# Moving the second gate computation and the row stores to the first attention body

**Profiler page.** One profiled execution on the slowest core, in us unless ns is written; L12 is line 12 of the kernel. 1 busy time (PEld: TensorE's weight loads), 2 busy tenths in 40 slices (PEclk: granted clock), 3 DMA queues, 4 the chain that ended last, 5 costly groups with the idle time before them and its releaser, 6 DMA issues. The chain is left out here.

```text
span 595.9 us, 10615 instructions
## 1 busy us (share of the span) xinstructions
PE 484.4 (81%) x3498; PEld 352.4 (59%) x3499; DVE 368.0 (62%) x903; ACT 285.0 (48%) x409; POOL 174.6 (29%) x182
## 2 busy tenths in 40 slices
PE   3846978898899789987435299999999899999980
PEld 3343323244344433423335289999999899999980
DVE  2497386669936993685849355737575375665440
ACT  1243769776886697784000143535353345353320
POOL 1006000000000000200000316647766466667642
PEclk9955989998999999988655589999999899999996
DMA  8350000000010011401032226565666365745432
GB/s 283 114 142 1 2 1 1 1 0 2 11 62 0 2 37 35 142 6 66 1 91 91 55 72 180 100 169 102 171 145 131 74 149 131 176 93 102 72 61 27
DMA packets 33239, 46.20 MB, mean 78 GB/s; under 512 B 5556, under 2 KB 24756, under 8 KB 33208
## 3 DMA queue, kind: packets, MB, share of 16 engines
q0 software_dynamic: 11936, 22.50, 18.5%
q1 hardware_dynamic: 21272, 23.30, 12.3%
HBM read 32.86 MB, written 12.93 MB: 77 GB/s over the span
## 5 line engine op out<-in xcount | busy, mean ns | idle before, releaser
L511 ACT ACTIVATE probs<-psS 128x1024 f32<-128x1024 f32 x128 | 123.9, 1023 | 16.6 <-PE psS L1157 16.5
L1336 PE MATMUL psS<-hs_hi,w_hi 128*128 128x256 f32 x400 | 115.5, 289 | 7.3 <-issue 3.9
L1336 PE MATMUL psS<-hs_lo,w_hi 128*128 128x256 f32 x400 | 114.3, 286 | 0.0
L1336 PE MATMUL psS<-hs_hi,w_lo 128*128 128x256 f32 x400 | 114.2, 286 | 0.0
L403 POOL DMA_INDIRECT out<-y_sel,idx_out x50 | 86.7, 1734 | 43.6 <-DVE y_sel L1041 31.9
L1336 PEld LDWEIGHTS psS<-hs_hi,w_hi 128*128 128x128 f32 x400 | 77.5, 194 | 9.1 <-issue 9.1
L1157 PE MATMUL psS<-qT,kT 96*128 96x512 bf16 x256 | 71.4, 391 | 11.4 <-ACT probs L511 9.6
L1336 PEld LDWEIGHTS psS<-hs_lo,w_hi 128*128 128x128 f32 x400 | 77.5, 194 | 0.0
L1336 PEld LDWEIGHTS psS<-hs_hi,w_lo 128*128 128x128 f32 x400 | 77.4, 194 | 0.0
L1266 PE MATMUL psY<-probs,v_aug 128*32 128x512 f32 x512 | 70.8, 626 | 0.0
L390 POOL DMA_INDIRECT h_sel<-h_rows,idx_in x50 | 52.2, 1043 | 41.0 <-PE psM L1322 17.4
(11 more groups left out here) (184 smaller groups left out, 813.1 us busy)
## 6 DMA issues: line engine op xcount, KB each, us to landing
w_in<-gateT SPq DMA_DIRECT2D x8, 512.0 KB
w_in<-upT SPq DMA_DIRECT2D x8, 512.0 KB, 4.1
w_in<-downT SPq DMA_DIRECT2D x8, 512.0 KB, 4.5
x_all<-x SPq DMA_DIRECT2D x4, 512.0 KB, 8.5
mod_rows<-mod_table SPq DMA_DIRECT2D x4, 512.0 KB, 6.9
h_rows<-h_nat SPq DMA_DIRECT2D x4, 512.0 KB, 3.1
out<-x_all SPq DMA_DIRECT2D x4, 512.0 KB, 3.9
h_rows<-mod_rows POOLq DMA_DIRECT2D x4, 512.0 KB
```

The lines of the kernel that those rows point to most:

```text
L511: act.activation(probs[:, gk % 4, 2 * pair:2 * pair + 2, :], psS[:, pair, :, :], ACT.Exp, scale=ATT_SCALE).then_inc(probs_done, 1)
L1336: mm = pe.matmul(ps[:, i * SW:(i + 1) * SW], w, v[:, k, :], start=at == 0, stop=at == 3 * KC - 1)
```

**Timings so far.**

- time, median of three: 597.59 us
- time of the profiled execution, and its span: 597.59 us, 595.9 us
- TensorE (PE) busy: 484.4 us, 81%
- VectorE (DVE) busy: 368.0 us, 62%
- ScalarE (ACT) busy: 285.0 us, 48%
- GpSimd (POOL) busy: 174.6 us, 29%
- mean granted TensorE clock: 0.902 of full

**Reference program.**

```python
mod = (_silu(L0_c) @ L0_wmod).reshape(L0_c.shape[0], 6, 1, -1)
sa, ca, ga, sb, cb, gb = (mod[:, i] for i in range(6))
ga = (2 * (ga >= 0) - 1) * jnp.maximum(jnp.abs(ga), 0.25)
gb = (2 * (gb >= 0) - 1) * jnp.maximum(jnp.abs(gb), 0.25)
h = _layernorm(x) * (1 + ca) + sa
x = x + ga * attention(h)
h = _layernorm(x) * (1 + cb) + sb
x = x + gb * experts(h)          # top-p weights over 8 experts
```

**Change tried.** The second gate computation moves from body 3 to the end of body 0, right behind the first; its scratch tiles are now `xhat` and `h_nat`, not `qkv` and `xhat`. GpSimd waits for the gates before its first reciprocal root, stores the rows, and then takes all four roots in one loop.

```diff
@@ GpSimd
             pool.wait_ge(consts, NCONST)
-            def root(b):
-                pool.wait_ge(ln_eps, b + 1)
-                pool.tensor_tensor(rstd[:, :], var_eps[:, :], minus_half[:, 0:TT], ALU.pow).then_inc(ln_rstd, 1)
-
-            for b in range(B - 2):
-                root(b)
             pool.wait_ge(modr_done, 3)
             for b in range(B):
                 pool.dma_start(h_rows[b * N:(b + 1) * N, C + E:ROW].rearrange("(t p) c -> p t c", p=P),
                                mod_rows[:, B + b:B + b + 1, :].broadcast_to([P, TT, C])).then_inc(scattered, 16)
-            for b in range(B - 2, B):
-                root(b)
+            with pool.Fori(0, B) as b:
+
+                pool.wait_ge(ln_eps, b + 1)
+                pool.tensor_tensor(rstd[:, :], var_eps[:, :], minus_half[:, 0:TT], ALU.pow).then_inc(ln_rstd, 1)
@@ VectorE, body
-                if not begin:
-
-                    dve.wait_ge(lo_done, 2 * B * TT + 1)
-                    dve.wait_ge(v_done, 2 * B * TT + 1)
-                    dve.wait_ge(xT_ps, B * KC)
-                    modulate_gates(1, qkv[:, :, 0:C], xhat[:, :, :])
@@ VectorE, end of body 0
                     modulate_gates(0, xhat[:, :, :], h_nat[:, :, :])
+                    dve.wait_ge(modr_done, 1)
+                    modulate_gates(1, xhat[:, :, :], h_nat[:, :, :])
                     dve.tensor_scalar(mod_rows[:, SCALE_ROW:, :], mod_rows[:, SCALE_ROW:, :], 1.0, None,
                                       ALU.add).then_inc(modr_done, 1)
-                    dve.wait_ge(modr_done, 2)
+                    dve.wait_ge(modr_done, 3)
```

**Forecast.** It took TensorE, waiting at the end of body 0 for VectorE's normalised input, as the bound: 597.6 + 3.8 = 601.4 us, plus a little for the clock, predicted 601.9 us, range 599.0 to 605.5.

**Effect.** Change in run time: +0.87%.

| | before | after |
|---|---|---|
| median | 597.25 us (19 runs) | 602.26 us (19 runs) |
| lowest to highest | 593.82 to 600.88 | 598.13 to 605.58 |
| ratio after / before | | 1.0087, 95% interval 1.0064 to 1.0109 |
| profiled execution, span | 595.9 us | 602.7 us |
| TensorE (PE) busy | 484.4 us, 81% | 487.2 us, 81% |

The change costs 0.87%, or 5.2 us of 597.25 (3.8 to 6.5 by the interval). The busy times barely tell: with the same instructions VectorE's sum grew by 1.0 us and TensorE's by 2.8 us. The place has to be read in the timeline.

A forecast was written before the change was run, and what follows sets the result against it.

The forecast's parts named there:

- clock term: Matmuls behind TensorE's longer idle time: a little for a lower clock, added to 601.4 us; 601.9 us predicted.
- TensorE is waiting for VectorE at the end of body 0, so there is no slack.: End of body 0: TensorE already idles 2.45 us before its transposes, so VectorE's gate work is on the path.
- TensorE was expected to run nearly without a gap from there on: TensorE after the transposes: nearly no gaps, so nothing makes up the longer idle time.
- The second gate set costs 3.8 us there.: VectorE, end of body 0: four more gate operations lengthen TensorE's idle time by 3.8 us, to about 6.3 us.
- Nothing comes back in body 3.: VectorE, last body: removing 3.7 us ahead of the yT copy gains nothing, as VectorE waits 2.64 us for TensorE anyway.
- The early stores and the loop of roots cost next to nothing: GpSimd: nothing waits for the row stores, moved some 120 us earlier; the loop costs a few tenths at most.
- the case that the longer hole brings TensorE to its lower level: Behind the hole, TensorE's lower clock for 3 to 4 us of dense work: 604.5 us, about one chance in four.

**Why the prediction was right, with the clock term under-rated.**

The forecast was 601.9 us (599.0 to 605.5), within 1% but slower as the likeliest case. Measured: 602.26 us, ratio 1.0087 (1.0064 to 1.0109), from 597.25 us. **The main cause is the place of four VectorE operations: they were put ahead of the normalisation for which TensorE was already waiting.** The same kernel with these four moved behind that normalisation, into a wait of VectorE's own, and the stores and the loop left early, takes 596.59 us, ratio 1.0000 (0.9975 to 1.0025).

Step by step:

- *TensorE is waiting for VectorE at the end of body 0, so there is no slack.* Right. Its idle time ahead of the transposes was 2.45 us before the change and 6.50 after it. TensorE was expected to run nearly without a gap from there on. It does stand still further on, 2.07 us ahead of 137.93 and 1.50 us ahead of 157.31 us before the change, but these waits for VectorE stayed as long (2.09 and 1.49 us), so they absorbed nothing.
- *The second gate set costs 3.8 us there.* Right: 3.84 us from the first operation of the first set to that of the second (107.89 to 111.73). The hole grew by 0.2 us more, because the four normalisations took 1.59 us in place of 1.38 while GpSimd issued the row stores (one of the four took 0.63 us, the others 0.41); with the stores issued about 90 us later they took 1.37 again. That didn't show in the total: 602.04 us, ratio 1.0096 (1.0072 to 1.0121). The Trainium skill, page "SBUF — State Buffer", section "Who interferes with whom", says that VectorE and GpSimd contend for a shared port pair, held exclusively for an instruction. The 1.59 against 1.37 us agree with it in sign, though no run here tells that port from another cause.
- *Nothing comes back in body 3.* Right. VectorE's 3.7 us there became waiting for TensorE: from one turned block to the next it took 9.50 us before the change and 9.51 after it. With unused operations of the same size put back the next turned block came at 251.70 us, without them at 251.66.
- *The early stores and the loop of roots cost next to nothing.* Right: with GpSimd's program as before the loss stayed (602.04 us, ratio 1.0096). The last normalisation of the second layer norm waited 1.12 us for its root in both kernels.
- *The clock: "a little" in the sum, 3 us with one chance in four.* This is the term that was mis-sized. The sum gave the clock 0.5 us (601.9 against 601.4), and the case that the longer hole brings TensorE to its lower level got one chance in four. The lower clock behind the large hole was there in each of the three profiled executions that had it unfilled, and cost 2.67, 1.64 and 2.19 us between the transposes and the first projection, mean 2.2. It was taken out alone by giving TensorE matmuls to run in the hole: the clock stayed at 1.00 and the kernel took 599.37 us, ratio 1.0042 (1.0013 to 1.0071), so about 2.7 us of the 5.2 came back. Over all recorded executions the mean granted clock was 0.894 for the changed kernel (20) and 0.903 for the filled one (12); this mean counts idle time too, so it gives a direction and no price. That the total came out within 0.4 us of the forecast is partly luck: the clock behind the hole cost less than the 3 us allowed for that case, and the small hole of 2.45 us isn't free of it either. It cost 0 in one profile and 1.32 us in another, which the change no longer pays. An estimate from these rows: 3.8 for the gates, 2.2 - 0.7 for the clock, 0.2 for the normalisations, 5.5 us; 5.2 were measured. From the first gate operation to the first projection it took 11.69 us before, 13.01 with the second set behind the normalisation, 15.75 with the hole filled, and 17.18, 17.94 and 18.42 with it open.

In the changed kernel the granted clock was at 0.50 from 115 to 118 us, while TensorE stood idle, and stayed there through the first work behind, to 124 us; from 124 to 127 us it was 0.94. The Trainium skill, "TensorE: Matmul & The Clock Gate", section "What's actually happening", puts it so: "the default state is throttled, and activity releases the throttle." The trace agrees: 0.50 from 118 to 124 us behind the hole, and 1.00 there when the hole was filled with matmuls.

What stays open: the profiled execution after the change is 6.8 us longer than that of before, 1.6 us more than the 5.2 us of the ratio. By the starts of the same TensorE groups it is 1.6 us ahead at 110 us, 5.1 us behind at 126, 6.2 at 170 and 6.7 at 316. Part of that is the clock again, which fell at other small gaps in the two executions. How often it does so at each gap isn't known from one profile per kernel.

**What to carry to other kernels.**

Ask of each engine's independent work who waits for the instruction behind it: put it behind the instruction that another engine is waiting for, into a stretch where its own engine waits. The same four operations cost 5 us ahead of the normalisation and nothing that could be measured 3 us later, behind it. Here the hole of TensorE that grew to 6.3 to 6.5 us cost more than its length in each of three profiles, 1.64 to 2.67 us, since the matmuls behind it ran at half the clock; count such a term as likely and not as an outlier.

**What the runs showed of the hardware that was not expected.**

Whether the clock falls at a short idle time of TensorE is not a fixed property of the program. After 2.45 us idle it stayed up in one profile and fell in another. In the timeline of TensorE a gap of 1.5 us was enough once, in six profiles of six kernels: before the change the transposes behind it ran at full speed,

```profile
157.31 1.06 PE L1133 MATMUL psM<-ident_b,q 128*96 128x128 bf16 x16 [1.50 <-DVE yn L724]
158.21 1.03 PE L1157 MATMUL psS<-qT,kT 96*128 96x512 bf16 x4
```

and after it the same ones took nearly twice as long:

```profile
161.86 1.90 PE L1125 MATMUL psM<-ident_b,q 128*96 128x128 bf16 x16 [1.49 <-DVE yn L720]
163.56 1.89 PE L1149 MATMUL psS<-qT,kT 96*128 96x512 bf16 x4
```

In the changed kernel the granted clock was 0.86 from 159 to 163 us and 0.71 from 163 to 167. The work ahead was not quite the same: there TensorE had also stood idle for 1.18 us ahead of 152.91 us, in the other profile for 0.29 us at that place. The other way round, the output projection at 137.93 us took 5.38 us before the change and 3.69 after it, at 143.08, behind gaps of 2.07 and 2.09 us; in the four variants it took 5.25 to 5.38. Two timelines can so differ by 1.7 us at a place that no edit touched, and a difference of that size in one trace need not be an effect of an edit. That holds for the 1.64 to 2.67 us above too. What carries them is that three profiles agree and that the kernel with the filled hole was faster by about 2.7 us over its runs.
